# Ten tables looked up by one-hot products instead of nine, a gather ring of two units, and new orders for every engine

**Profile.** One profiled execution on the slowest core, in us unless ns is written; L12 is line 12 of the kernel. 1 busy time (PEld: TensorE's weight loads), 2 busy tenths in 40 slices (PEclk: granted clock), 3 DMA queues, 4 the chain that ended last, 5 costly groups with the idle time before them and its releaser, 6 DMA issues.

```text
span 120.9 us, 1913 instructions
## 1 busy us (share of the span) xinstructions
PE 102.4 (85%) x685; PEld 87.9 (73%) x685; DVE 54.3 (45%) x121; ACT 65.0 (54%) x115; POOL 73.5 (61%) x79
## 2 busy tenths in 40 slices
PE   0555999999999999779999688699995869994993
PEld 0213887787888788578998587698895569993890
DVE  0799599799899960013344202023420102351120
ACT  5499759999999875326354432325433233331111
POOL 2787777773777876777767677776777700005000
PEclk9999999999999999999999999999999999999999
DMA  3995996447389611211223132121222200002000
GB/s 50 245 270 99 272 256 207 160 92 203 114 241 333 156 46 43 61 54 46 64 62 99 57 97 78 48 65 43 71 79 78 61 22 0 0 5 60 6 0 1
DMA packets 7266, 11.91 MB, mean 99 GB/s; under 512 B 3389, under 2 KB 4343, under 8 KB 7258
## 3 DMA queue, kind: packets, MB, share of 16 engines
q1 hardware_dynamic: 4909, 7.17, 21.6%
q0 software_dynamic: 2272, 4.57, 13.9%
q10 hardware_dynamic: 77, 0.07, 0.2%
HBM read 11.01 MB, written 0.00 MB: 91 GB/s over the span
## 4 chain that ended last, share of the span: by engine, by line
POOL 41%; PE 29%; issue 15%; DVE 5%; DMA 4%; ACTq 3%; ACT 2%; SPq 0%
POOL feat L312 41%; PE psX L353 7%; PE psX L354 7%; PE psG L393 6%; PE psL L421 3%; ACTq L249 3%; DMA feat<-in_tbl,idx 2%; DVE onehot_v L586 2%; DVE featT L618 2%; DMA ids_rows<-in_ids_t 2%; PE psL L435 2%; PE psG L368 1%; PE psL L411 1%; PE psL L334 1%; ACT hi L485 1%
## 5 line engine op out<-in xcount | busy, mean ns | idle before, releaser
L312 POOL DMA_INDIRECT feat<-in_tbl,idx x68 | 71.1, 1045 | 24.1 <-issue 20.1
L393 PE MATMUL psG<-featT 128*123 128x108 f32 x256 | 28.6, 271 | 1.3 <-ACT featT L479 1.3
L393 PEld LDWEIGHTS psG<-featT 128*123 128x123 f32 x256 | 28.1, 188 | 1.5 <-ACT featT L479 1.5
L586 DVE TENSOR_SCALAR onehot_v<-ids_rel 125x512 fp32r<-125x512 f32 x63 | 25.0, 431 | 3.5 <-PE psX L354 3.1
L353 PE MATMUL psX<-onehot_v,hi 125*128 125x512 f32 x63 | 25.3, 402 | 0.0
L354 PE MATMUL psX<-onehot_v,lo 125*128 125x512 f32 x63 | 25.3, 401 | 0.0
L592 DVE COPY z<-psG 27x216 f32<-27x216 f32 x32 | 12.2, 383 | 28.7 <-PE psG L393 28.2
L479 ACT ACTIVATE featT<-psX 128x512 f32<-128x512 f32 (+1 forms) x21 | 17.5, 842 | 11.9 <-PE psX L354 5.9
L516 ACT ACTIVATE z<-psG 27x216 f32<-27x216 f32 x32 | 10.9, 340 | 18.6 <-PE psG L393 18.2
L421 PE MATMUL psL<-zT,w1z 128*128 128x128 f32 x96 | 13.5, 277 | 1.1 <-DMA zT<-z 1.1
L353 PEld LDWEIGHTS psX<-onehot_v,hi 125*128 125x128 f32 x63 | 12.4, 197 | 2.7
(11 more groups left out here) (35 smaller groups left out, 84.8 us busy)
## 6 DMA issues: line engine op xcount, KB each, us to landing
whole<-in_tbl SPq DMA_DIRECT2D x9, 448.0 KB
feat<-in_tbl,idx POOLq DMA_INDIRECT x68, 2.5
w1z<-in_w_pairs SPq DMA_DIRECT2D x1, 768.0 KB
w<-in_W SPq DMA_DIRECT2D x1, 512.0 KB
whole<-in_tbl SPq DMA_DIRECT2D x9, 52.0 KB
bottomT<-in_bottom_t SPq DMA_DIRECT2D x1, 256.0 KB, 4.3
w1b<-in_w_bottom SPq DMA_DIRECT2D x1, 256.0 KB
zT<-z SPq DMA_DIRECT2D x3, 39.0 KB
```

The lines of the kernel that those rows point to most:

```text
L312: nc.gpsimd.indirect_dma_start(feat[:, k % FU, i, :], None, tables[f - 1], bass.IndirectOffsetOnAxis(idx[:, t, f - 1:f], 0)).then_inc(rows ...
L393: done = nc.tensor.matmul(psG[n % 2][0:FS * (GS - 1) + F, g // GB, (g % GB) * GS * F:(g % GB + 1) * GS * F], later, four[:, :, 0:F], start ...
L586: nc.vector.tensor_scalar(onehot_v[:, k % RV, :], ids_rel[0:Q, q % RI], float(r), None, ALU.is_equal).then_inc(onehot_v_made, 1)
```

**Old kernel.**

| | before |
|---|---|
| median of three runs (lowest to highest) | 123.38 us (122.71 to 125.14) |
| the profiled execution | 122.71 us, span 120.9 us |
| TensorE matmul busy | 102.4 us, 85% of the span |
| GpSimd busy | 73.5 us, 61% |
| ScalarE busy | 65.0 us, 54% |
| VectorE busy | 54.3 us, 45% |
| chain that ended last | GpSimd gathers 41%, TensorE 29%, issue 15% |

**Reference program.**

```python
e = jnp.stack([tbl_0[ids[:, 0]], tbl_1[ids[:, 1]], ..., tbl_25[ids[:, 25]]], axis=1)
all_emb = jnp.concatenate([bottom_output[:, None, :], e], axis=1)      # 512 x 27 x 128
gram = jnp.einsum('bfd,bgd->bfg', all_emb, all_emb)
z = gram[:, _TRIU_I, _TRIU_J]                                          # 351 pairs
h = jnp.concatenate([z, bottom_output], axis=1)
h = jnp.maximum(h @ W_top1 + b_top1, 0.0)                              # 479 -> 512
h = jnp.maximum(h @ W_top2 + b_top2, 0.0)                              # 512 -> 256
y = h @ W_top3
```

**Modification.**

`MORE` gets a second table, feature 9, with 1,250 rows, which makes ten chunks of 125; it is looked up on TensorE instead of gathered. Sixteen tables a tile are left to gather, in four units of four (before: four units of four and one of a single table), 64 gathers instead of 68. `FU` goes from 3 to 2, so a unit waits for the transpose of the unit two before it. ScalarE makes none of the first table's one-hot matrices and one for each of the other nine. The plans of TensorE, ScalarE, VectorE and SyncE are written anew.

```diff
-MORE = [24]
+MORE = [24, 9]
...
-    CHUNKS_A = [1, 1, 1, 1, 1, 1, 1, 1, 1]
+    CHUNKS_A = [0, 1, 1, 1, 1, 1, 1, 1, 1, 1]
...
-    FU = 3
+    FU = 2
...
-    PE_PLAN = steps("""i0 i1 i2 i3 i4 i5 s0 t0 s1 i6 i7 t1 s2 s3 i8 t2 s4 t3 t4 s5 s6 t5 s7 t6 s8 t7 g0 g1 t8 t9 g2 g3 g4
-        t10 g5 g6 t11 g7 a0 t12 a1 a2 a3 b0 t13 t14 b1 g8 g9 t15 g10 g11 c0 a4 t16 a5 a6 a7 t17 b2 b3 c1 a8
-        t18 t19 a9 a10 g12 g13 g14 g15 a11 b4 b5 c2 a12 a13 a14 a15 b6 b7 c3""")
-    ACT_PLAN = steps("""i0 i1 o1 i2 h0 i3 h1 o1 h2 o1 i4 e0 y0 h3 i5 k0 e1 y1 h4 o2 e2 i6 i7 h5 e3 y2 h6 o2 e4 i8 y3 y4 h7
-        e5 h8 o1 e6 y5 o1 e7 y6 e8 y7 z0 z1 y8 y9 z2 z3 z4 y10 z5 z6 y11 z7 a0 y12 a1 b0 y13 y14 z8 z9 y15
-        z10 z11 c0 y16 a2 a3 y17 b1 a4 y18 y19 a5 z12 z13 z14 z15 p b2 c2 a6 a7 b3""")
-    DVE_PLAN = steps("""o10 l0 o1 l1 o4 l2 o9 l3 o6 l4 o10 l5 o4 l6 o10 l7 o3 l8 o6 z0 z1 z2 z3 z4 z5 z6 z7 a0 a1 b0 z8 z9
-        z10 z11 a2 a3 b1 c1 a4 z12 z13 z14 z15 a5 b2 a6 a7 b3 c3""")
+    PE_PLAN = steps("""i0 i1 i2 i3 i4 s0 i5 t0 s1 i6 s2 i7 t1 s3 i8 i9 t2 s4 s5 t3 s6 t4 s7 s8 t5 s9 t6 t7 g0 g1 t8 g2 g3
+        t9 g4 g5 t10 g6 g7 t11 a0 a1 g8 t12 a2 a3 g9 g10 t13 b0 b1 g11 t14 c0 a4 a5 a6 t15 a7 g12 b2 b3 g13
+        c1 a8 g14 a9 a10 g15 a11 b4 b5 c2 a12 a13 a14 a15 b6 b7 c3""")
+    ACT_PLAN = steps("""i0 i1 i2 h0 o1 h1 i3 h2 o2 e0 i4 y0 h3 i5 e1 h4 k0 o1 e2 i6 y1 i7 h5 e3 y2 h6 o2 e4 i8 i9 h7 e5 y3
+        h8 o1 e6 y4 h9 o1 e7 o1 e8 y5 e9 y6 y7 z0 z1 y8 z2 z3 y9 z4 z5 y10 z6 z7 y11 a0 z8 y12 a1 z9 z10 y13
+        b0 z11 y14 c0 a2 y15 a3 z12 b1 z13 a4 z14 a5 z15 p b2 c2 a6 a7 b3""")
+    DVE_PLAN = steps("""o7 l0 o3 l1 o1 l2 o14 l3 o3 l4 o13 l5 o4 l6 o10 l7 o5 l8 o7 l9 o6 z0 z1 z2 z3 z4 z5 z6 z7 a0 z8 a1
+        z9 z10 b0 z11 a2 a3 z12 b1 z13 c1 z14 a4 z15 a5 b2 a6 a7 b3 c3""")
...
-    SP_PLAN = steps("""w0 w1 w2 w3 k w4 w5 w6 w7 w8 m p0 p1 p2 p3""")
+    SP_PLAN = steps("""w0 w1 w2 w3 k w4 w5 w6 w7 w8 w9 m p0 p1 p2 p3""")
```

**Outcome.** Slower: a run takes 5.8% more time than it did.

| | before | after |
|---|---|---|
| median (lowest to highest, 12 runs each) | 123.57 us (122.71 to 126.26) | 130.96 us (129.46 to 132.90) |
| the profiled execution | 122.71 us, span 120.9 us | 130.60 us, span 128.8 us |
| TensorE matmul busy | 102.4 us | 110.3 us |
| GpSimd busy | 73.5 us | 70.9 us |

The changed kernel is slower: ratio 1.058, 95% interval 1.053 to 1.062. The ratios here leave disturbed executions out, while the medians and the traces of five of the experiments do not, so a ratio need not equal the quotient of two medians.

The account below looks back on a forecast made before the run. The prediction took GpSimd to set the pace before the last gather, with the smaller ring cancelling its saving, then a longer tail: 123.4 + 4.5 - 1, about 127 us; forecast 127.0 us, range 123.6 to 129.0.

Parts of the forecast that it names:

- where the waits lie: GpSimd's gathers: each unit waits for the transpose two units before; units 2, 3, 5, 7, 8 start at 17, 26, 38, 50, 55 us.
- the ring gives back what the four gathers saved: GpSimd's gathers: waits for the smaller ring cancel the saving; gathers end at 95 us, where they ended before (95.4).
- The saving: On GpSimd: removing four gathers and the four one-table transposes takes away about 5 us.
- the tail: After the last rows land: layer work between the four last Gram steps makes the last one end 4 to 5 us later.
- a return of 1 us from the earlier first low split: At the first lookup: the earlier first low split may return about 1 us; the sum subtracts 1.
- TensorE's work: On TensorE: ten added chunks take about 4.6 us; net work grows by about 4 us, against slack of little more than 5.

**Why the prediction was right in direction and too small in size.**

- **The main cause: the ring of two.** GpSimd gathers four tables at a time, a unit, into a buffer of the ring, which is free again when TensorE has transposed the unit. With a ring of three and everything else as changed the kernel took 124.1 us (ratio to the kernel before 0.996, interval 0.984 to 1.007); the change as it was took 131.0 (1.058). A ring of two put into the kernel before, alone, took 129.8 against 123.9 (1.042). So the ring is worth 6 to 7 us by the medians, and the tenth lookup with the new orders costs nothing that can be measured within that interval. The mechanism is in the traces: GpSimd waited 8.9 us in five places for transposes that stand behind lookups in TensorE's order, where it had waited 2.4 us once, and with the ring of three it waited for none. The traces show less of the time than the medians: the last transpose started at 99.9 us with two buffers and 95.8 with three, 4.1 us apart, and these two executions took 130.6 and 126.4 us.

- **Right: where the waits lie.** The prediction had units 2, 3, 5 and 7 waiting behind lookups, and unit 8 behind the tenth. They started at 18.5, 27.5, 40.1, 53.5 and 58.5 us, against 17, 26, 38, 50 and 55.

- **The step that failed: "the ring gives back what the four gathers saved", 5 us for 5 us.** The prediction had the last gather end at 95 us and called that the time before, 95.4; in fact 95.4 is the end of the last gather but one, and the last ended at 96.7. In the changed kernel it ended at 98.1, 3.1 us later than forecast and 1.5 later than before. The saving was sized rightly: gathers and issue took 5.1 us less. The waits for the ring grew by 6.5 us. The units that waited started 1.5 to 3.5 us later than forecast, because the prediction let every lookup run at full pace and no transpose wait for its rows. The first lookup ran at half pace until 16.6 us instead of 14.7, and the transpose of unit 4 waited 1.4 us for rows that took 7.6 us to land, behind the loads of the last table and the weights. Such landings could be read in the trace before: the gathers that started before 40 us took 5.2 us in the median and up to 7.3 to land. In the trace of the changed kernel both delays are on the path: a row that lands late holds the transpose, which holds a buffer, which holds the next unit. With a ring of three the same transpose did not wait.

- **Right in size: the tail.** Work of layers 1 to 3 put between the last Gram steps was to cost 4 to 5 us; the last Gram step ended 4.7 us later after the last landing. What this work costs by itself is not shown, for no run put the old order of the tail back. With a ring of three the tail was as long, and the last rows landed 2.5 us earlier than in the kernel before, which pays for about half of it; yet the median was that of the kernel before. The traced execution was the longest of its four (126.4 us), so what covers the other half in the others stays open.

- **Not firm: a return of 1 us from the earlier first low split** (the step that makes the low part of the first table). In the profiled execution the first lookup started 0.6 us earlier, but 14 instead of 8 of its matmuls ran at half pace, and it ended 0.5 us later. In four other executions with the same plans it ended 0.0 to 1.0 us earlier. The sum took the whole microsecond off, and the profiled execution gave none of it.

- **Missing: the clock.** In the profiled execution two blocks of the last layer 1 ran at half pace, 1.6 us that no term held. It is not firm: another execution of the same kernel had none of it. Added matmuls that kept TensorE busy in three idle stretches brought 129.7 us (ratio 1.039), 1.3 us less by the medians and 2.3 by the ratios; those of the tail alone left the median at 130.3 beside 130.4, with ratios of 1.034 and 1.051. How much the clock costs stays open; the ring of three, which took the loss away, had the two slow blocks in its trace as well.

- **The sum, redone.** The prediction added 4.5 us for the tail, nothing for the ring and minus 1 for the first lookup to 123.4. The profiled executions have 122.7 + 1.6 (the last rows land later) + 4.7 (tail) + 1.6 (slow blocks) = 130.6 us.

- **TensorE's work was not the limit.** Without eight of the tenth table's ten chunks, 3.6 us of matmuls, the kernel took 132.7 us: TensorE waited 5.2 us for the next rows instead, and its granted clock behind that wait was 0.50. An earlier low clock, 0.66 from 45 to 50 us, delayed the ring there, and the last gather started 1.6 us later than with all ten chunks.

**What to carry to other kernels.**

The size of a ring is priced by walking through its producer's waits, one unit after another, with the consumer's order as it stands, and with the slowest landing seen in that stretch instead of the median. A ring one buffer too small can turn a late event of the consumer, or a late landing, into time of the producer. Where work moves from the producer to the consumer, first ask which of the two will pace the other afterwards: here four gathers fewer bought nothing with either ring; with three buffers the kernel took as long as before, with two it took 5.8% longer.

**What the runs showed of the hardware.**

- Taking 3.6 us of matmuls away made the kernel no faster, if anything slower (132.7 us beside 131.0): TensorE idled 5.2 us instead, and its granted clock was 0.50 from 60 to 65 us.
- Between 40 and 45 us the gathers and the loads of a table and the weights together moved 324 GB/s at a DMA share of 1.04, and a gather of 128 rows issued at 37.2 us took 7.55 us to land, where the median was 2.6. The Trainium skill, "DMA: Bandwidth & Descriptors", section on queues, rings and completion order, says that each engine takes the queues in turn, packet by packet; the late landing fits that, but no run here took the loads away.
- The low clock moves from one execution to the next: after an idle stretch of 1.8 us the same blocks of layer 1 were 1.71 us apart in one execution (granted clock 0.50 from 120 to 122 us) and 1.13 in another (1.00 from 122 to 124 us).
- From 60 us on every gather took 0.94 or 0.95 us on GpSimd; earlier many took longer, most of them up to 3.2 us, and in two executions one of 10.3 and one of 11.3 us. With a ring of three, where GpSimd ran through without a wait, 64 gathers took 71.8 us, and 68 in the kernel before 71.1. What made the early ones long was not tested.
